# Start-up of a two-layer cross-attention kernel: order and issuer of early transfers, place of the Wq1 split, and more throwaway products

**Profile.** One profiled execution on the slowest core, in us unless ns is written; L12 is line 12 of the kernel. 1 busy time (PEld: TensorE's weight loads), 2 busy tenths in 40 slices (PEclk: granted clock), 3 DMA queues, 4 the chain that ended last, 5 costly groups with the idle time before them and its releaser, 6 DMA issues.

```text
span 525.3 us, 7145 instructions
## 1 busy us (share of the span) xinstructions
PE 496.8 (95%) x2318; PEld 337.0 (64%) x2318; DVE 331.2 (63%) x461; ACT 301.6 (57%) x459; POOL 203.8 (39%) x160
## 2 busy tenths in 40 slices
PE   8799698978999999999999999999999999899997
PEld 7556356655767677675767686667676776426776
DVE  4648756486748773887568764977487748834211
ACT  2166251627883687448863887278836884347580
POOL 6207003630563337611843076505633351005462
PEclk9999895989999999999999999999999999959999
DMA  8952614060505350343116240615051500600011
GB/s 259 231 181 52 167 36 103 0 163 0 121 3 125 95 124 15 83 122 83 41 41 158 62 96 0 162 40 120 3 127 49 121 4 0 158 4 0 1 41 40
DMA packets 36511, 42.40 MB, mean 81 GB/s; under 512 B 15634, under 2 KB 19348, under 8 KB 36484
## 3 DMA queue, kind: packets, MB, share of 16 engines
q1 hardware_dynamic: 34788, 41.07, 30.9%
q10 hardware_dynamic: 1696, 1.00, 0.8%
HBM read 11.41 MB, written 5.24 MB: 32 GB/s over the span
## 4 chain that ended last, share of the span: by engine, by line
PE 75%; DVE 6%; POOL 5%; ACT 5%; issue 4%; SPq 3%; DMA 1%; POOLq 0%; DVEq 0%; ACTq 0%
PE psP L468 9%; PE psP L470 8%; PE psP L469 8%; PE psS L630 6%; PE psS L597 5%; PE psA L475 4%; PE psA L477 4%; PE psA L476 4%; PE psF L742 3%; PE psF L646 3%; PE psS L634 3%; PE psP L646 3%; PE psF L649 3%; PE psP L649 2%; SPq L369 2%
## 5 line engine op out<-in xcount | busy, mean ns | idle before, releaser
L1479 POOL TENSOR_TENSOR h_lo<-h_f,h_hi 128x512 fp32r<-128x512 f32 x64 | 86.4, 1365 | 167.8 <-ACT h_hi L976 167.5
L1232 DVE TENSOR_REDUCE mx<-psS 128x8 f32<-128x512 f32 x128 | 82.4, 685 | 23.8 <-PE psS L597 12.9
L995 ACT ACTIVATE probs<-psS 128x512 f32<-128x512 f32 x128 | 70.3, 594 | 44.4 <-PE psS L634 18.3
L597 PE MATMUL psS<-kb_hi,q_hi 128*128 128x512 f32 x128 | 55.9, 471 | 4.0 <-DVE mx L1232 2.0
L630 PE MATMUL psS<-qs,ks 128*128 128x512 f32 x120 | 50.7, 438 | 5.7 <-DMA qs<-q_lo 5.3
L468 PE MATMUL psP<-n_hi,w_hi 128*128 128x512 f32 x128 | 52.4, 409 | 1.1 <-DVE n_lo L1272 0.6
L970 ACT ACTIVATE h_f<-psP,b1f 128x512 f32<-128x512 f32 x64 | 44.0, 687 | 12.9 <-PE psP L470 8.9
L469 PE MATMUL psP<-n_lo,w_hi 128*128 128x512 f32 x128 | 50.2, 392 | 0.0
L470 PE MATMUL psP<-n_hi,w_lo 128*128 128x512 f32 x128 | 50.1, 392 | 0.0
L630 PEld LDWEIGHTS psS<-qs,ks 128*128 128x128 f32 x120 | 23.1, 192 | 28.4 <-issue 12.4
L468 PE MATMUL psP<-h_hi,w_hi 128*128 128x512 f32 x96 | 40.8, 425 | 0.0
(11 more groups left out here) (171 smaller groups left out, 1063.9 us busy)
## 6 DMA issues: line engine op xcount, KB each, us to landing
qs<-q_hi SPq DMA_DIRECT2D x128, 128.0 KB, 2.4
qs<-q_lo SPq DMA_DIRECT2D x64, 128.0 KB, 2.4
x_raw<-in_xT SPq DMA_DIRECT2D x8, 512.0 KB, 4.2
outT<-res SPq DMA_DIRECT2D x16, 256.0 KB, 2.1
raw_w<-in_w1T SPq DMA_DIRECT2D x1, 1024.0 KB, 7.0
raw_w<-in_w2T SPq DMA_DIRECT2D x1, 1024.0 KB, 9.5
ks<-kt_hi_scratch SPq DMA_DIRECT2D x28, 32.0 KB, 2.0
raw_wq<-in_wqT SPq DMA_DIRECT2D x2, 256.0 KB, 4.5
```

Source lines behind the costliest of these rows:

```text
L597: last = pe.matmul(psS[:, c, :], q_hi[l][:, c, tok], kb_hi[l][:, c, :], start=True, stop=not masked)
L995: act.activation(probs[:, p % NPB, :], psS[:, p % 2, :], ACT.Exp, scale=SCALE).then_inc(pr_ready[l], 1)
L1232: dve.tensor_reduce(mx[l][:, i, c * HC:(c + 1) * HC], psS[:, c, :].rearrange("p (h k) -> p h k", k=KEYS), AXX, ALU.max).then_inc(mx_ready[ ...
L1479: pool.tensor_tensor(h_lo[:, g, :], h_f[:, g % NHF, :], f(h_hi[:, g, :]), ALU.subtract).then_inc(h_lo_ready, 1)
```

**Starting point.**

- median of three runs: 525.04 us
- profiled execution, its own time: 527.35 us
- span of its trace: 525.3 us
- mean granted TensorE clock: 0.968 of full speed
- TensorE matmul busy: 496.8 us (95%)
- VectorE busy: 331.2 us (63%)
- ScalarE busy: 301.6 us (57%)
- GpSimd busy: 203.8 us (39%)
- TensorE waits for the lo transfers, up to 110 us: 5.3 us in 2 waits, longest 3.2 us
- DMA share, 15 to 20, 20 to 25, 25 to 30 us: 1.01, 1.08, 1.05

**Task.**

```python
# x: (4, 1024, 256); ctx: (4, 64, 256); 16 heads of 16
def layer0(q, k):                      # no key is masked here
    o = attention(q @ Wq0.T + bq0, k @ Wk0.T + bk0, k @ Wv0.T + bv0) @ Wo0.T + bo0
    return layernorm(q + o) * gamma + beta
def layer1(q, k):                      # causal over 1024 queries x 64 keys
    a = attention(q @ Wq1.T + bq1, k @ Wk1.T + bk1, k @ Wv1.T + bv1) + q
    a = layernorm(a) * ln_g + ln_b
    return gelu(a @ W1.T + b1) @ W2.T + b2 + a
out = layer1(layer0(x, ctx), ctx)
```

**Modification.** Wq1 moves ahead of Wv1 in the late loads, and all late loads now wait until the first pair of scores of the first tile is done. The four lo transfers of the first tile are issued by ScalarE behind the key rows, in place of SyncE. In the first step ScalarE scales and rounds Wq1 after the sixth exponential, ahead of the first reciprocals, and VectorE makes the remainder ahead of the normalising. Throwaway products are added: seven behind the turned maxima of the first step; in the second step three behind each of the first three maximum blocks and ten behind the turned maxima. One call of hold_clock's product is two instructions in the trace, since its operands are fp32.

```diff
--- before.py
+++ after.py
@@ -289,7 +289,7 @@
         out_ready = sem("out_ready")
 
 
-        W_ORDER = {"wq0": 1, "wo": 2, "wq1": 3, "w1": 4, "w2": 5}
+        W_ORDER = {"wq0": 1, "wq1": 2, "wo": 3, "w1": 4, "w2": 5}
         KB = KC + 1
         KV_COUNT = {"kt0": 1, "v0": 2, "kt1": 3, "bias0": 4, "v1": 5, "bias1": 6}
 
@@ -355,7 +355,7 @@
                 src = maskT[t.batch(), :, tok] if isinstance(t.i, int) else maskT[bass.ds(t.batch(), 1), :, tok].rearrange("b k s -> (b k) s")
                 sp.dma_start(mask_raw[MROW:, :], src).then_inc(loaded["mask"], 16)
 
-            def stack_queries(l, t, tx):
+            def stack_queries(l, t, tx, lows=True):
 
                 if l == 0:
                     wait_alone(sp, sync_passed, (st_ready[1], t.count(PAIRS, -PAIRS)))
@@ -367,9 +367,10 @@
                 for j in range(PPC):
                     for row in (Q_HI, Q_AGAIN):
                         sp.dma_start(f(qs[row:row + QROW, :, j, :]), f(q_hi[l][QROW * j:QROW * (j + 1), :, :])).then_inc(stacked[l], 16)
-                wait_alone(sp, sync_passed, (q_lo_ready[l], t.count(KC, KC)))
-                for j in range(PPC):
-                    sp.dma_start(f(qs[Q_LO:Q_LO + QROW, :, j, :]), f(q_lo[l][QROW * j:QROW * (j + 1), :, :])).then_inc(stacked[l], 16)
+                if lows:
+                    wait_alone(sp, sync_passed, (q_lo_ready[l], t.count(KC, KC)))
+                    for j in range(PPC):
+                        sp.dma_start(f(qs[Q_LO:Q_LO + QROW, :, j, :]), f(q_lo[l][QROW * j:QROW * (j + 1), :, :])).then_inc(stacked[l], 16)
 
             def spread_maximum(t):
 
@@ -424,8 +425,8 @@
             store_keys(0)
 
             def late_loads():
+                load("wq1", raw_wq1[:], chunked(wqT1))
                 load("wv1", raw_wv1[:], chunked(wvT1))
-                load("wq1", raw_wq1[:], chunked(wqT1))
                 load("w1", raw_w1[:], chunked(w1T))
                 load("w2", raw_w2[:], chunked(w2T))
                 load("causal", raw_const["causal"][:], const("causal"))
@@ -433,8 +434,9 @@
 
             def step(tn, tx, ty, tv, to):
                 if tx is not None:
-                    stack_queries(0, tx, tx)
+                    stack_queries(0, tx, tx, ty is not None)
                 if tx is not None and ty is None:
+                    wait_alone(sp, sync_passed, (st_ready[0], 1))
                     late_loads()
                 if tn is not None:
                     load_tile(tn)
@@ -837,6 +839,9 @@
                         wait(pe, sqsum_ready[1], tv.count(1, 1))
                         statistic(psF[:, 1, :], zsum[:], var_ready[1])
                     scores_max(0, tx, i)
+                    if second and i < SUB - 1:
+                        pe.wait_ge(v2_ready, 2)
+                        hold_clock(psP[:, 0, :], 3)
                     if third and i < SUB - 1:
                         wait(pe, q_lo_ready[0], tx.count(KC, KC))
                         hold_clock(psA[:, 0, :], 3)
@@ -854,6 +859,11 @@
                 turn_max(0, tx, tx, ty)
                 if first:
                     context_values(raw_wv0, B - 1)
+                    pe.wait_ge(mx_ready[0], SUB * KC)
+                    hold_clock(psF[:, 1, :], 7)
+                if second:
+                    pe.wait_ge(v2_ready, 2)
+                    hold_clock(psP[:, 0, :], 10)
                 if to is not None:
                     w2(to, 1, FG - 1, FG, ty, tv)
                 attention(0, tx, tn, tx, ty, tv, to)
@@ -962,6 +972,9 @@
             act.wait_ge(kt_stored[0], 16 * 2 * KC)
             for to, src in key_rows(0, 0):
                 act.dma_start(to, src).then_inc(ks_loaded[0], 16)
+            act.wait_ge(q_lo_ready[0], KC)
+            for j in range(PPC):
+                act.dma_start(f(qs[Q_LO:Q_LO + QROW, :, j, :]), f(q_lo[0][QROW * j:QROW * (j + 1), :, :])).then_inc(stacked[0], 16)
 
             def gelu(t, g, rounded=True):
                 wait(act, w1_done, t.count(FG, g + 1))
@@ -1067,6 +1080,8 @@
                 neg_max_0(tx)
                 for p in range(PAIRS):
                     exponential(0, tx, p, tx)
+                    if first and p == PPC + 1:
+                        weights_q1()
                     if p == PPC + 1 and tv is not None:
                         normal_hi(1, tv)
                     if p == PPC + 1:
@@ -1081,7 +1096,6 @@
                 reciprocals(0, tx, 1, tx)
                 if first:
                     keys_hi(1, psA)
-                    weights_q1()
                 if tv is not None:
                     act.preload_act_table_set("gelu_and_others")
                 for g in range(FG):
@@ -1344,6 +1358,8 @@
                     normal(1, tv)
                 if tv is not None:
                     normal_lo(1, tv)
+                if first:
+                    weights_q1_lo()
                 normalise(0, tx, (0,))
                 if first:
                     wo_low()
@@ -1366,7 +1382,6 @@
                     folded_biases(0)
                 centre_x(tx, ty)
                 if first:
-                    weights_q1_lo()
                     add_projection(tx)
                     context_values(1)
                     max_rows()
```

**Estimate beforehand.** In the first 66 us the queries' arrival in qs, VectorE's c0 and the clock were taken to bound TensorE; 0.2 + 0.5 + 0.9 = 1.6 us turned 525.0 into 523.4 us, range 521.0 to 525.1 us.

**Effect.** Run time stayed within half a per cent, down by 0.41%.

The changed kernel takes 522.75 us (median of 6, 521.57 to 524.25) against 524.63 us (median of 6) for the kernel before: ratio 0.9959, 95% interval 0.9941 to 0.9977. A second set of executions gave 522.92 us (12 executions) against 524.52 us, ratio 0.9970 (0.9950 to 0.9990). The gain is 1.6 to 1.9 us, 0.3 to 0.4%.

What follows compares the result with a forecast made beforehand.

Steps and rivals of the forecast that it cites:

- First pair: First tile's first scores: lo transfers land near 23.5 us, seven throwaway products then set the start at about 24.7; gain 0.2 us.
- Wq1 split: End of first step: remainder of Wq1 made in VectorE's idle time, so the next queries' product loses its 0.49 us wait; gain 0.5 us.
- Second step: TensorE's 3.21 us wait: throwaway products keep the clock at 1.00, five pairs fall from about 0.95 to 0.71 us; gain 0.9 us.
- nine products that slow the maxima: Second step: nine throwaway instructions slow the maxima by about 0.6 us, which the wait for the lo transfers hides.
- the second fall of the clock, at 79 us: Behind narrow products that the change leaves alone: this fall should stay; no gain or loss counted.
- What reaches the end: Whole kernel: TensorE is busy for 95% of the span, so the start-up's saving should reach the end almost whole.
- The other side: First step: late Wq1 delays ScalarE's reciprocals 1 to 2 us, throwaway products outlast transfers; 526.7 us; slower by over 0.3%: 0.07.

**Why the prediction was right, and where its steps missed.**

The forecast was 523.4 us, faster by 1.6 us; measured were 522.75 and 522.92 us, faster by 1.9 and 1.6 us. The sum came out, partly by luck: one term was less than half of what was measured, two had a wrong step in them, and not all that the start-up saved reached the end.

**The main cause.** Two parts make the gain, and in time it was seen only where both stand. The remainder of Wq1 taken out from between c0 and the output projection brings the second tile's first scores forward by 1.3 us; the throwaway products of the second step keep TensorE's clock at 1.00 through the second tile's pairs, which brings the next transfers forward by another 0.9 to 1.6 us. The changed kernel with the split put back took 524.18 us, without those products 524.59 us, and the kernel before takes 524.5 to 524.7 us; a kernel with these two parts and nothing else took 523.5 us (ratio 0.9976, 0.9953 to 0.9999). At the marks in the traces each part's effect is plain; in time the intervals of the kernels with one part (0.9975 to 1.0019 and 0.9978 to 1.0022) still overlap a little with that of the second set of the whole change (0.9950 to 0.9990).

**First pair, 0.2 us forecast.** Said was that the lo transfers, issued by ScalarE, land near 23.5 us, and that the seven throwaway products then set the start of the first pair. The size was about right (0.1 us on average), the reason was wrong. In the changed kernel without the seven products the pair still starts at 24.36 us, after 1.48 us of waiting for the transfers. ScalarE, after the key rows, was done issuing at 21.15 us (18.46 + 2.69), SyncE before at 21.73 us; TensorE started another 3 us later either way. With the late weights held back and ScalarE as issuer, but neither the Wq1 split moved nor products added, issuing ended only at 22.46 us (19.79 + 2.67) and the pair started at 24.43 us all the same. So neither the issuer nor the absent late weights brought the data forward much. The Trainium skill, "DMA: Bandwidth & Descriptors", section "Issuing engines are not separate DMA queues", says that starting transfers from several engines saves only the issuing sequencer's time; these traces agree: the changed kernel saved 0.58 us in issue, and the start of the pair gained 0.1 us on average. The forecast's 23.5 us is close to the time at which the DMA engines were done, and not to that at which TensorE was released. In the kernel without the seven products (busy us and count of PE, PEld, DVE, ACT and POOL, then the clock, the DMA share and GB/s):

```profile
22.00:23.25 1.25, 0.89 (x5) 0.43 (x3) 0.25 (x1) 0.59 (x1) 0.00 (x0) 1.00 1.10 213
...
23.50:24.30 0.80, 0.00 (x0) 0.00 (x0) 0.80 (x2) 0.00 (x0) 0.00 (x0) 1.00 0.00 0
```

The DMA engines were busy throughout (share 1.10) until 23.25 us though no late weights were under way, moved almost nothing from 23.50 us on, and the pair started at 24.36 us. What fills the last 0.9 us no run here tells.

**Wq1 split, 0.5 us forecast.** The mechanism was right, its size was not: it measured 1.3 us. The 0.49 us were read from the idle time in front of the query product, but a matmul's end is modelled in the profile; from the start of the matmuls before it to its own start it took 2.38 us before (44.33 to 46.71) and 1.53 us after (43.77 to 45.30), so 0.85 us. Another 0.43 us came behind it: between this product and the second tile's first scores 4.29 us passed in every trace with the split in its old place and 3.86 to 3.87 us in every trace with it in the new one. There TensorE had waited for GpSimd's sum of squares (1.82 us long before, 1.30 us after), which needs c0 as well. Before the change:

```profile
42.08 2.41 POOL L1401 TENSOR_TENSOR x_lo<-x_raw,x_hi 128x1024 fp32r<-128x1024 f32 x1
42.71 2.06 DVE L1188 SCALAR_TENSOR_TENSOR wq_lo<-raw_wq,vec,wq_hi 128x256 fp32r<-128x256 f32 x1
44.45 1.23 POOL L1419 TENSOR_TENSOR kb_hi<-kt_hi,head 128x512 fp32r<-128x512 f32 x1
50.20 1.12 PE L742 MATMUL psF<-sqsum,ones 128*128 128x512 f32 x2 [0.50 <-POOL sqsum L1495]
```

The remainder is made in two halves. Where the change puts them GpSimd is idle, and they took 0.48 us each. Here the first took 2.06 us and the second, from 44.70 us, 1.26 us: the first ended 0.28 us after GpSimd's x_lo (42.08 + 2.41), the second 0.28 us after the first half of GpSimd's kb_hi (44.45 + 1.23). In all four traces with the old place both halves end 0.27 to 0.29 us behind these two. The Trainium skill, "SBUF — State Buffer", section "Who interferes with whom", says that a VectorE instruction with two inputs in SBUF contends with a GpSimd instruction that reads SBUF. The trace agrees for both halves. By these numbers most of the 3.25 us was spent beside GpSimd's work; no run moved that work alone to test it.

**Second step, 0.9 us forecast.** The mechanism and the size were right as far as the next transfers, though the working was not: five pairs that each gain 0.24 us would be 1.2 us. Only three gaps between the second tile's exponentials were slow, 0.85 to 1.05 us before and 0.71 us after, 0.63 us in all; the rest, 0.16 us each, came ahead of the first exponential and behind n_hi, the rounded normalised tile. The way from the second tile's first pair to the issue of the layer-1 queries shrank from 13.79 to 12.82 us (14.38 us in the changed kernel without these products). The nine products that slow the maxima were hidden by the wait, as forecast. What failed is the step that the second fall of the clock, at 79 us, stays as it was. In all four traces without these products its half-speed time was 13.6 to 13.7 us; in six with them it was 10.2, 10.2, 10.3, 17.1, 17.1 and 17.1 us, and it began at 74 to 77 us. From the second tile's first pair to the third step's throwaway block that makes 39.2 to 42.6 us with them (40.7 on average) and 41.2 to 42.4 us without (41.5 on average of four): 0.8 us are left on average, with a spread larger than that.

**What reaches the end.** Said was that what the start-up saves reaches the end almost whole. By SyncE's issue of the layer-1 queries the two traces of the changed kernel were 3.3 and 3.2 us ahead of the trace before (71.98 and 72.16 against 75.32 us). Of that 0.5 to 0.6 us lie between the second tile's first scores and its first pair, a stretch that stands in no term of the forecast, and 0.3 to 0.5 us at the first pair; in both places the trace before was the slowest of all ten, so a part of it is chance. Without these two, 0.1 us for the transfers, 1.3 us for the split and 1.0 us for the second step make 2.4 us, where 1.6 us were forecast and 1.6 to 1.9 us measured. The longer or shorter second fall is where a part can be lost; how much is not shown. The forecast of the time was therefore nearer than its terms.

**The other side**, that Wq1 comes too late for ScalarE, did not happen: ScalarE rounded Wq1 at 28.96 us, while TensorE made the first value products, and the reciprocals followed at 30.43 us with 0.57 us to spare.

**Open.** Four kernels with one of the two main parts, or with one and the transfers, measured ratios of 0.9991, 1.0001, 1.0 and 0.9997. If the parts simply added up, each should show about half of the gain. Each interval by itself leaves room for that; that all four came out near 1 is not explained.

**What to carry to other kernels.**

Where a small preparation can stand in an engine's idle time ahead of the chain in place of within it, look also at what else waits for the chain: here the sum of squares gave 0.43 us on top of the 0.85 us at the product whose wait the profile named. Read the length of such a piece beside what runs next to it: the same two halves took 0.88 us with GpSimd idle and 3.25 us beside it. A wait of TensorE that cannot be shortened can be filled with throwaway products that end when the data lands. Read what they bring at the next fixed mark and at the end: here they kept the clock at 1.00 in six traces of six, and by themselves did not shorten the kernel. Take a second trace before explaining a difference of 2 us that lies behind such a fall.

**What the runs showed of the hardware.**

The same program can lose the clock for different lengths: two traces of the changed kernel agree within 0.3 us up to 72 us, and then stand at half speed for 17.1 and 10.3 us between 70 and 95 us, with the third step 2.26 us apart. A wait of about 1.6 us in the first step cost the clock in some executions and not in others: it fell behind it in a trace of the kernel with only the Wq1 split moved, where TensorE had waited 1.62 us for the transfers, and not in that of the kernel before, where it had waited 2.09 us.

An instruction of VectorE with two inputs in SBUF took 2.06 and 1.26 us where an instruction of GpSimd ran beside it, ending 0.28 us behind that one, and 0.48 us where GpSimd was idle. From the end of DMA activity (23.50 us) to the release of the waiting TensorE (24.36 us) passed about 0.9 us.
